# One wait on GpSimd for two expert tiles in place of one wait for each

### What is the reference?

```
x = x + gnn(layernorm(x), adj, a0, a1, a2, a3)
t = layernorm(x)
probs = softmax(t @ gate_w + gate_b)
top_probs, top_idx = top_k(probs, 2);  top_probs /= sum(top_probs)
hidden = silu(t @ w1[e]) * (t @ w2[e])          # 128 -> 256, of the two experts e
x = x + sum over the two experts of top_probs * (hidden @ w3[e])    # 256 -> 128
```

### Which lines change?

In both passes GpSimd waited for a tile's sums, sent that tile, waited for the next one's sums and sent that one. Now it waits once, for the sums of the later of the two, and then sends both. The wait and the increment of s_turn2, which nothing waits for, are made once for each pair. The last two tiles of a pass are still taken one by one.

```diff
             def first_out(n, u, i, on):
+                if behind(u, i):
+
+                    done(pool, s_y, n, u, -1)
+                    pool.sem_inc(s_turn2, 1)
                 for d in behind(u, i):
-                    done(pool, s_y, n, u, -d)
-                    pool.sem_inc(s_turn2, 1)
                     at = (u - d) % S
                     for k in range(2):
                         pool.indirect_dma_start(
```

### Where does the old version spend its time?

The page is one execution under the profiler, slowest core; times in us unless marked ns, Lnnn a source line. Parts: engine busy times, 40 slices in busy tenths (PEclk is TensorE's granted clock), DMA queues, the critical chain, the costliest instruction groups (busy, mean ns, idle before and its releaser), DMA issues.

```text
span 749.4 us, 17725 instructions
## 1 busy us (share of the span) xinstructions
PE 692.6 (92%) x4422; PEld 564.8 (75%) x4423; DVE 503.5 (67%) x1706; ACT 424.6 (57%) x1011; POOL 520.3 (69%) x670
## 2 busy tenths in 40 slices
PE   4789999999999998689999999999999999999996
PEld 2355555555555665569999999999899999999995
DVE  2789999999999999766656656565344444444443
ACT  7999999999999995133333333333233333333331
POOL 4235787777877877577777767667576676766666
PEclk9999999999999999579999999999999999999999
DMA  5233444453222310186999977675698777777750
GB/s 163 73 110 111 131 129 129 130 139 102 91 90 87 91 47 31 29 262 182 296 303 303 300 255 242 218 243 189 211 299 257 231 238 235 248 232 238 241 196 9
DMA packets 127460, 133.26 MB, mean 178 GB/s; under 512 B 16362, under 2 KB 98545, under 8 KB 127378
## 3 DMA queue, kind: packets, MB, share of 16 engines
q1 hardware_dynamic: 107008, 94.66, 41.8%
q0 software_dynamic: 15616, 34.38, 13.4%
q10 hardware_dynamic: 4754, 3.25, 1.4%
HBM read 52.28 MB, written 41.19 MB: 125 GB/s over the span
## 4 chain that ended last, share of the span: by engine, by line
PE 44%; ACT 28%; issue 14%; POOL 10%; DVE 2%; DMA 1%; POOLq 0%; SPq 0%; ACTq 0%; DVEq 0%
PE psS L1168 23%; PE bank L1191 11%; ACT late L663 9%; POOL out_dram L625 8%; ACT h L695 7%; ACT late L671 6%; ACT late L653 4%; PE bank L1181 3%; PE bank L1069 3%; POOL second_list L613 2%; PE psS L1056 2%; ACT hT L661 1%; PE bank L1116 1%; ACT x1T L689 1%; PE bank L1085 1%
## 5 line engine op out<-in xcount | busy, mean ns | idle before, releaser
L1168 PE MATMUL psS<-X,late 128*128 128x256 f32 (+1 forms) x1280 | 246.8, 340 | 0.0
L1002 DVE TENSOR_TENSOR X<-silu,psS 128x512 f32<-128x512 f32 x144 | 99.1, 688 | 170.9 <-PE psS L1168 165.6
L1168 PEld LDWEIGHTS psS<-X,late 128*128 128x128 f32 x1280 | 200.3, 193 | 16.0 <-ACT X L711 0.4
L706 ACT ACTIVATE silu<-psS 128x512 f32<-128x512 f32 x144 | 86.0, 597 | 199.6 <-PE psS L1168 194.4
L625 POOL DMA_INDIRECT out_dram<-xin x144 | 141.6, 984 | 68.2 <-issue 60.6
L613 POOL DMA_INDIRECT second_list<-xin x144 | 143.4, 996 | 52.8 <-issue 49.2
L591 POOL DMA_INDIRECT first_list<-stage,slot x128 | 130.2, 1017 | 50.4 <-issue 38.0
L1191 PE MATMUL bank<-wts,X 128*128 (+1 forms) x1152 | 152.5, 275 | 0.7 <-issue 0.7
L1191 PEld LDWEIGHTS bank<-wts,X 128*128 128x128 f32 x1152 | 140.1, 192 | 1.1 <-issue 1.0
L1056 PE MATMUL psS<-late,hT 128*128 128x512 f32 x256 | 118.7, 607 | 2.8 <-ACT late L663 2.8
L1017 DVE SCALAR_TENSOR_TENSOR xin<-bank,xin 128x128 f32<-128x128 f32 x288 | 87.4, 345 | 28.8 <-PE bank L1191 25.9
(11 more groups left out here) (156 smaller groups left out, 818.5 us busy)
## 6 DMA issues: line engine op xcount, KB each, us to landing
late<-wts SPq DMA_DIRECT2D x160, 256.0 KB
xin<-second_list SPq DMA_DIRECT2D x48, 262.0 KB
X<-in_x_dram SPq DMA_DIRECT2D x32, 256.0 KB, 2.8
late<-in_adj_dram SPq DMA_DIRECT2D x32, 256.0 KB, 3.4
xin<-first_list SPq DMA_DIRECT2D x48, 134.0 KB
xin<-second_list SPq DMA_DIRECT2D x48, 131.0 KB
wts<-in_L_ffn_w_dram SPq DMA_DIRECT2D x48, 128.0 KB
xin<-first_list SPq DMA_DIRECT2D x48, 67.0 KB
```

Of the source, the lines that this page charges most:

```text
L1002: v.tensor_tensor(hid[:, u % HIDS, :], silu[:, u % 2, :], psU[u % 2], ALU.mult).then_inc(s_hid[u % TURNS], 1)
L1168: last = mm(out[:, c * W2 + rows.start:c * W2 + rows.stop], at[:, half * H + c * P:half * H + (c + 1) * P], xT[:, u % XTS, rows], start=Tr ...
```

### What were the times without the change?

| | |
|---|---|
| time, median of 3 runs | 751.69 us (750.53 to 752.8) |
| the profiled execution, its own time | 751.17 us |
| its span in the trace | 749.4 us |
| mean granted TensorE clock | 0.977 |
| busy: PE, DVE, ACT, POOL | 692.6, 503.5, 424.6, 520.3 us |

### What did the forecast say?

TensorE was taken to set the pace through both expert passes, at 2.84 us a tile in mid-pass, with GpSimd following. The sum was 751.7 + 2.5 (end of program) + 2.6 (between passes) = 756.8 us, range 754.6 to 758.4.

### Faster or slower?

Run time went up by 0.75%.

The changed kernel takes 756.26 us (median of 10 runs, 755.54 to 758.27) against 750.84 us before (10 runs, 749.25 to 752.8): ratio 1.0075, 95% interval 1.006 to 1.0089, so 4.5 to 6.7 us slower. Its profiled execution took 755.22 us and has a span of 753.5 us; the one of before took 751.17 us.

What follows compares the result with a forecast made beforehand.

Steps and rivals of the forecast that it cites:

- The end of the program: Second pass's end: sends of tiles 70 and 71 queue behind those of 68 and 69, last at 748.86, not 746.38: +2.48 us.
- Between the passes: SyncE's reload waits for tile 67, which leaves 2.58 us later behind tile 66's two sends; TensorE's restart moves along.
- nothing changes in mid-pass: Mid-pass: four sends take 5.16 us, inside two TensorE tiles of 5.68 us; twelve buffers hide the later start.
- each tile is sent as soon as it is summed: GpSimd's sends before the change: tile 69's first starts 0.87 us after its sums; the old wait cost nothing.
- dropping a wait saves nothing: GpSimd's sends: the spacing is the same 1.29 us between tiles, with a wait, and inside one.
- a longer pause leaves TensorE's low clock as it is: TensorE's restart between the passes: granted clock 0.56 in 2 us, which a longer gap should leave unchanged.
- The way named as the strongest one to no slowdown: Sends follow at 0.98 us, low-clock stretch falls into the longer gap (1.6 us back): +0.7, 752.4 us; same 0.07.

### Why was the prediction right?

The prediction was 756.8 us: 751.7 before, 2.5 us at the end of the program and 2.6 us between the two expert passes. Measured were 756.26 us, 5.4 us above the median of before, and both places are where it put them. The main cause of the slowdown: a pair's later tile now leaves behind two sends of the earlier one, 2 x 1.29 = 2.58 us later than before, and at two places of the program nothing is left to hide that. One changed pair at the end of the first pass (tiles 66 and 67) costs 0.35% by itself, and one at the end of the second pass (tiles 68 and 69) 0.40%; the full change costs 0.75%.

- The end of the program, forecast +2.48 us because the sends of the last tiles queue behind those of tiles 68 and 69: right. From TensorE's last matmul group to the last send it is 5.05 us before and 7.53 us after. With only tiles 68 and 69 of the second pass paired it is 7.52 us. In the changed kernel the eight last sends start 1.29 us apart, the first of them 3.55 us after tile 68's sums, where it was 0.87 us. In the kernel before, two of the spacings are 1.39 us, as the send waits for its sums there; so of these 2.7 us 0.2 are made up, and the last send is 2.5 us later.
- Between the passes, forecast +2.58 us because SyncE's reload waits for tile 67, the later of its pair: right. TensorE's pause there went from 2.96 to 5.56 us. In two other kernels that left the first pass as it was it is 3.29 and 3.31 us, so the growth is 2.2 to 2.6 us.
- That nothing changes in mid-pass, because the buffers hide the later start: right for the second pass, where one wait for two in tiles 0 to 57 gave 750.9 us against 751.05 us (ratio 0.9985 to 1.0006). In the first pass the same edit cost 0.34%. TensorE lost nothing inside that pass either (203.40 us from its first steady tile to its last group in both kernels); GpSimd was still 1.2 us late with tile 67 when it ran out. That was not foreseen, and a good part of it is a stop of 1.5 us between two sends of tile 56, which the kernel before has as well but makes good in time. The lateness is worth 1.1 to 1.2 us of the 1.5 to 3.6 us that this kernel lost; where the rest comes from is open. The sum held in spite of this miss, since the two delays don't add: with all pairs changed, tile 67 leaves 2.6 us late by its own pairing, and the stop's delay is made up by then (its first send starts 3.47 us after its sums, 0.88 us before). The prediction did not reckon with that; it is luck for the sum.
- That each tile is sent as soon as it is summed: true at the ends of both passes, which the forecast rests on, but not after that stop. There GpSimd sends without a pause from 495.52 to 508.43 us in the kernel before, too.
- That dropping a wait saves nothing: nothing in the runs speaks against it. With both waits and both increments kept, but moved ahead of the four sends, the kernel took 757.76 us against 751.74 us, ratio 1.0071 to 1.0102, which overlaps the 1.006 to 1.0089 of the change; a small gain from the dropped waits is not excluded. The Trainium skill, page "DMA: Bandwidth & Descriptors", section "Anatomy of one DMA — SWDGE (gpsimd) path", says that a semaphore wait happens on the issuing sequencer ahead of dispatch. The trace agrees as far as it goes: the spacing is 1.29 us with a wait in it and without.
- That a longer pause leaves TensorE's low clock as it is: right in the profile of the change (0.61 and 0.54 in two windows of 2 us, 0.56 and 0.59 before), but not safe over many runs. In the kernel with one wait for two in tiles 0 to 57 of both passes, four such windows read 0.70, 0.50, 0.50 and 0.59, and its second pass took 208.09 us in place of 206.92; in the kernel with only tiles 68 and 69 paired the clock stayed at 1.00 and it took 206.12 us. The mean clock is 0.9758 over 12 runs of the changed kernel, and 0.9785 and 0.9798 over two series of the kernel before, 34 runs, none below 0.977. Of the 12 runs the six at 0.974 took 756.4 to 758.3 us, the six at 0.976 to 0.981 took 755.2 to 756.1 us, and the profiled one is the fastest, at 0.981. So the profile shows the change at its cheapest. Part of the lower mean costs nothing: after TensorE's last work the clock falls too, and this stretch is 1.9 us longer in the changed kernel, which makes 0.001 (an estimate from the windows at the end of both). The rest may be the 0.3 us between the 5.1 us forecast and the 5.4 us measured; it isn't shown. The Trainium skill, page "TensorE: Matmul & The Clock Gate", section "Part 1: The HAM clock gate (the "warmup" mystery)", knows two states, 1.2 and 2.4 GHz. The traces agree: whole windows read 0.50 or 1.00, and the values between are windows that hold both (a window of 0.70 reads 1.00, 0.81 and 0.50 in its first pieces of half a microsecond).

The way named as the strongest one to no slowdown did not come about. Sends with no wait between them do not follow at 0.98 us; in every kernel the smallest distance is 1.28 us. Nor did the low-clock stretch fall into the pause in the profile of the changed kernel: TensorE idles at a granted clock of 1.00 there, and the next window reads 0.61, when it works again. In three other kernels with a longer pause the clock did fall while TensorE idled (both waits ahead of the four sends; one wait in tiles 0 to 57 of the first pass, and of both passes). But it stayed low long enough behind the pause that the second pass took 207.36 to 208.09 us, not less than the 206.92 us of before. And the 1.6 us that this way was to give back were too many: with no low stretch at all the pass took 206.12 us, 0.8 us less.

### What carries over to other kernels?

Merging waits on an engine that follows the bottleneck costs nothing where buffers hide it, and its full length where a stage runs out: look at the last tiles of each stage and at what waits for them, not at the share of busy time. A follower at 2.58 us of work in 2.84 us makes up little, here about 0.3 us a tile, so a delay of 4 us reaches a dozen tiles ahead. Pair the work in mid-stage if there is a reason to, but leave the last pairs single, and enough of them: at the end of the first pass here six pairs left single were too few, as the kernel with one wait in tiles 0 to 57 still lost 1.5 to 3.6 us. And delays at the same place need not add: the larger one can hide the smaller.

### What did the runs show of the hardware?

- An indirect send of 128 rows keeps GpSimd busy for 0.98 us (up to 1.07 in the first pass), and the next one starts 0.30 us after its end, so mostly 1.29 us after its start. This holds with a wait between them that is already met and without one, and for rows of padding too (from 530 to 532 us of the changed kernel the sends run on and the DMA engines move 0 GB/s).
- GpSimd stops once in each pass for about 1.5 us beyond the usual 1.29 us between two sends, at the same send in all eight kernels: between the two sends of tile 56 in the first pass (2.79 us before, 2.80 us with other waits), and between those of tile 30 in the second (1.81 us idle, at 630.73 us before and 635.51 us after). What stops it wasn't tried.
- After a pause of TensorE of 3 to 6 us the low clock comes in different lengths in the eight profiles, from none to some four windows of 2 us, and begins in some while TensorE idles, in others when it works again; the second pass then takes 206.12 to 208.09 us. That is one part of the scatter between executions. Another of the same size lies ahead of the pause: in three kernels with the same first pass TensorE's last group of it starts at 530.86 to 532.72 us.
